# Sixteen output products in the last head's wide slots and the drain, with the attention output reloaded by token block

## The diff under test

Sixteen products of Wo, the first four output tiles (o 0 to 3) by four token blocks, become jobs of the slots: one in each of the last head's slots 11 to 15 and of the three slots after (token blocks 0 and 1), and eight in eight slots that are added (token blocks 2 and 3). The remaining 48 products keep their form. ao_dram is laid out by token block and aoT takes the layout of xnT, so that a block is loaded once the ternary products that read the same block are done: its first fourteen chunks (seven heads) in slots 8 to 11 of the last head, the last head's two chunks when that block's weighted sums are stored. The early products add y through four buffers of their own (ye) and are stored as they end. The loads of Wo's third and fourth parts move to the added slots.

```diff
--- before.py
+++ after.py
 NU = H * NT
-NSLOT = NU + 3
+NSLOT = NU + 11
+N_EARLY = 16
...
+    if NU - 5 <= s < NU + 3:
+        return ("O", (s - NU + 5) % 4, (s - NU + 5) // 4)
+    if NU + 3 <= s < NU + 11:
+        return ("O", (s - NU - 3) % 4, 2 + (s - NU - 3) // 4)
     if s >= NU:
...
 F_NO = {key: k for k, key in enumerate(F_LIST)}
+E_LIST = [key for key, _ in JOBS if key[0] == "O"]
+E_NO = {key: k for k, key in enumerate(E_LIST)}
 QP_NO = {key: k for k, key in enumerate(key for key, _ in JOBS if key[0] == "QP")}
...
     kp_dram = nc.dram_tensor("kp_dram", [H, T], BF16, kind="Internal").ap()
-    ao_dram = nc.dram_tensor("ao_dram", [2 * H, 128, T], BF16, kind="Internal").ap()
+    ao_dram = nc.dram_tensor("ao_dram", [4, 128, 2 * H, 512], BF16, kind="Internal").ap()
     y_dram = nc.dram_tensor("y_dram", [C, T], F32, kind="Internal").ap()
...
         yb = [over(f"yb{k}", 512, F32, "es0", 2048 * k) for k in range(NYB)]
+        ye = [over("ye0", 512, F32, "raw0"), xy[1], xy[2], xy[0]]
...
         d_ao = [sem(f"d_ao{k}") for k in range(2)]
-        d_aoT = [sem(f"d_aoT{k}") for k in range(H)]
+        d_aoA = [sem(f"d_aoA{k}") for k in range(4)]
+        d_aoB = [sem(f"d_aoB{k}") for k in range(4)]
+        d_ye = [sem(f"d_ye{k}") for k in range(4)]
+        d_eo = [sem(f"d_eo{k}") for k in range(4)]
         d_wo = [sem(f"d_wo{k}") for k in range(4)]
...
+            def load_heads(tb):
+                sp.wait_ge(p_job, JOB[("F", NCH - 1, tb)] + 1)
+                for k in range(2):
+                    sp.wait_ge(d_ao[k], 16 * 4 * (H - 1))
+                lo = tb * NCH * 512
+                sp.dma_start(out=aoT[:, lo:lo + 14 * 512].rearrange("p (c t) -> p c t", t=512),
+                             in_=ao_dram[tb][:, 0:14, :]).then_inc(d_aoA[tb], 16)
+            def load_last_head(tb):
+                for k in range(2):
+                    sp.wait_ge(d_ao[k], 16 * (4 * (H - 1) + tb + 1))
+                lo = (tb * NCH + 14) * 512
+                sp.dma_start(out=aoT[:, lo:lo + 2 * 512].rearrange("p (c t) -> p c t", t=512),
+                             in_=ao_dram[tb][:, 14:16, :]).then_inc(d_aoB[tb], 16)
+            def load_ye(k):
+                _, o, tb = E_LIST[k]
+                f = F_NO[("F", o, tb)]
+                if k == 0:
+                    sp.wait_ge(v_rp, 4 * len(ROPES))
+                elif k < 4:
+                    sp.wait_ge(d_y[k % 3], 16 * len([n for n in range(len(F_LIST)) if n % 3 == k % 3]))
+                else:
+                    sp.wait_ge(d_eo[k % 4], 16 * (k // 4))
+                sp.wait_ge(d_y[f % 3], 16 * (f // 3 + 1))
+                sp.dma_start(out=ye[k % 4][:],
+                             in_=y_dram[o * 128:(o + 1) * 128, tb * 512:(tb + 1) * 512]
+                             ).then_inc(d_ye[k % 4], 16)
             for s in range(NU + 2):
...
                     turn_p(s - 2)
+                if s in (NU - 8, NU - 7, NU - 6, NU - 5):
+                    load_heads(s - NU + 8)
+                if s == NU - 6:
+                    load_last_head(0)
+                if s == NU - 2:
+                    load_last_head(1)
+                if s == NU - 7:
+                    load_ye(0)
+                if s >= NU - 5:
+                    load_ye(s - NU + 6)
                 if s >= NU:
...
-            sp.wait_ge(p_job, JOB[F_LIST[-1]] + 1)
-            for h in range(H):
-                for k in range(2):
-                    sp.wait_ge(d_ao[k], 16 * 4 * (h + 1))
-                sp.dma_start(out=aoT[:, 2 * h * T:(2 * h + 2) * T].rearrange("p (c t) -> p c t", c=2),
-                             in_=ao_dram[2 * h:2 * h + 2].rearrange("c p t -> p c t")).then_inc(d_aoT[h], 16)
-            for k in range(3):
-                sp.wait_ge(d_y[k], 16 * len([f for f in range(len(F_LIST)) if f % 3 == k]))
+            load_last_head(2)
+            load_ye(8)
+            load_last_head(3)
+            for k in range(9, N_EARLY):
+                load_ye(k)
...
                 sp.wait_ge(d_pt[k], 16 * (NU // 4))
-            for n in range(64):
-                o, tb = n // 4, n % 4
+            for n in range(48):
+                o, tb = 4 + n // 4, n % 4
                 if n >= NYB:
...
                              ).then_inc(d_yb[n % NYB], 16)
+            for k in range(4):
+                sp.wait_ge(d_eo[k], 16 * (N_EARLY // 4))
             for k in range(NYB):
-                sp.wait_ge(d_out[k], 16 * len([n for n in range(64) if n % NYB == k]))
+                sp.wait_ge(d_out[k], 16 * len([n for n in range(48) if n % NYB == k]))
...
                              in_=xy[k % 3][:]).then_inc(d_y[k % 3], 16)
+            def store_early(k):
+                _, o, tb = E_LIST[k]
+                copied(gp, JOB[E_LIST[k]])
+                gp.dma_start(out=ap["OUTT"][o * 128:(o + 1) * 128, tb * 512:(tb + 1) * 512],
+                             in_=ye[k % 4][:]).then_inc(d_eo[k % 4], 16)
...
                     store_y(F_NO[main_job(s - 1)])
+                if s >= 1 and main_job(s - 1) and main_job(s - 1)[0] == "O":
+                    store_early(E_NO[main_job(s - 1)])
                 for h, g, half in weighed(s):
                     copied(gp, JOB[("OV", h, g, half)])
-                    gp.dma_start(out=ao_dram[2 * h + half][:, g * 512:(g + 1) * 512],
+                    gp.dma_start(out=ao_dram[g][:, 2 * h + half, :],
                                  in_=ao[half][:]).then_inc(d_ao[half], 16)
+                if s > NU + 2:
+                    if s == NU + 3:
+                        gp.wait_ge(p_s, NU)
+                        gp.wait_ge(p_job, JOB[("OV", H - 1, 3, 1)] + 1)
+                    load_wo(2 + (s - NU - 3) // 4, (s - NU - 3) % 4)
                 if s >= NU:
...
                     load_wo(0, qt - 4)
-            gp.wait_ge(p_s, NU)
-            gp.wait_ge(p_job, len(JOBS))
-            for n in range(64):
-                o, tb = n // 4, n % 4
+            store_early(N_EARLY - 1)
+            for n in range(48):
+                o, tb = 4 + n // 4, n % 4
                 gp.wait_ge(v_o, n + 1)
...
                              in_=yb[n % NYB][:]).then_inc(d_out[n % NYB], 16)
-                if n < 16 and n % 2 == 1:
-                    load_wo(2 + n // 8, n % 8 // 2)
...
+            def o_part(key, c0, c1):
+                _, o, tb = key
+                n = JOB[key]
+                if key == E_LIST[0]:
+                    pe.wait_ge(d_wo[0], 64)
+                if o == 0:
+                    pe.wait_ge(d_aoA[tb], 16)
+                    pe.wait_ge(d_aoB[tb], 16)
+                bank = open_job(n)
+                for c in range(c0, c1):
+                    m = pe.matmul(bank, wo[0][c // 8][:, (c % 8) * 512 + o * 128:(c % 8) * 512 + o * 128 + 128],
+                                  aoT[:, (tb * NCH + c) * 512:(tb * NCH + c + 1) * 512],
+                                  start=c == 0, stop=c == NCH - 1)
+                m.then_inc(p_job, 1)
             for s in range(NSLOT):
...
                 key = main_job(s)
-                part = f_part if key and key[0] == "F" else q_part
+                part = o_part if key and key[0] == "O" else f_part if key and key[0] == "F" else q_part
                 if key:
...
                               wo[o // 4][c // 8][:, (c % 8) * 512 + (o % 4) * 128:(c % 8) * 512 + (o % 4) * 128 + 128],
-                              aoT[:, c * T + tb * 512:c * T + (tb + 1) * 512],
+                              aoT[:, (tb * NCH + c) * 512:(tb * NCH + c + 1) * 512],
                               start=c == 0, stop=c == NCH - 1)
...
             pe.wait_ge(a_es, NU)
-            for n in range(len(JOBS) - 4, len(JOBS)):
-                copied(pe, n)
-            pe.wait_ge(d_wo[0], 64)
-            for c in range(NCH):
-                if c % 2 == 0:
-                    pe.wait_ge(d_aoT[c // 2], 16)
-                for n in range(8):
-                    o_mm(n // 4, n % 4, c)
-            for o in range(2, NT):
+            for o in range(4, NT):
                 if o % 4 == 0:
                     pe.wait_ge(d_wo[o // 4], 64)
+                if o == 5:
+                    for n in range(len(JOBS) - 4, len(JOBS)):
+                        copied(pe, n)
                 if o < NT - 1:
-                    pe.wait_ge(v_o, 4 * (o - 2) + 4)
+                    if o >= 6:
+                        pe.wait_ge(v_o, 4 * (o - 6) + 4)
                     for c in range(NCH):
...
                     for tb in range(4):
-                        pe.wait_ge(v_o, 4 * (o - 2) + tb + 1)
+                        pe.wait_ge(v_o, 4 * (o - 6) + tb + 1)
                         for c in range(NCH):
...
+            def o_copy(key):
+                n = JOB[key]
+                k = E_NO[key]
+                ve.wait_ge(d_ye[k % 4], 16 * (k // 4 + 1))
+                ve.wait_ge(p_job, n + 1)
+                ve.tensor_tensor(ye[k % 4][:], jbank(BANK[n]), ye[k % 4][:], ALU.add).then_inc(v_job, 1)
```

(5 more changed lines are left out.)

## What the kernel has to compute

```python
xn = _layernorm(x)
out = softmax(q @ k.T * scale, causal) @ v
geo_out = softmax(qp[..., :, None] * kp[..., None, :], causal) @ v
out = out + scales * (geo_out - out)
...
return x + out @ Wo + (xn @ q_weight.T + bias)
```

## Where the time went without the edit

| | |
|---|---|
| median of 3 executions | 1229.24 us (1221.65 to 1337.32) |
| profiled execution, slowest core (core 6) | span 1242.2 us |
| spans of the eight cores in it | 1211.2 to 1242.2 us |
| busy share of PE / DVE / ACT / POOL | 89% / 61% / 42% / 12% |
| chain that ended last, by engine | PE 71%, DMA 11%, DVE 7%, issue 6% |

### One profiled run, no edit

How to read it: one execution, slowest core, us unless ns; L and a number is a source line. 1 busy time by engine, 2 the same in 40 slices (tenths; PEclk the granted TensorE clock), 3 DMA queues, 4 the chain that set the end, 5 groups by cost and what they waited for, 6 DMA issues and landing times.

```text
span 1242.2 us, 18460 instructions; the slowest of 8 cores (1211.2 to 1242.2 us)
## 1 busy us (share of the span) xinstructions
PE 1105.3 (89%) x5416; PEld 513.5 (41%) x5416; DVE 755.3 (61%) x1685; ACT 525.5 (42%) x982; POOL 153.3 (12%) x285
## 2 busy tenths in 40 slices
PE   0699998999998989999989999988976589999996
PEld 0355543444444444444444444433432234444442
DVE  1576546787678678788778779759765702112111
ACT  0444423566366466566566566546644500000000
POOL 2000000101101111111111111110111002211111
PEclk9999998888889999999999999989988789999998
DMA  9945112957857986866986886994797397974551
GB/s 178 247 151 176 42 26 72 184 104 148 155 119 159 137 166 140 163 161 135 162 187 126 167 189 137 151 174 107 146 175 111 73 341 168 234 252 136 164 159 68
DMA packets 228258, 189.10 MB, mean 152 GB/s; under 512 B 184504, under 2 KB 184632, under 8 KB 226112
## 3 DMA queue, kind: packets, MB, share of 16 engines
q1 hardware_dynamic: 202144, 108.18, 41.7%
q0 software_dynamic: 26016, 79.74, 26.9%
HBM read 122.83 MB, written 41.98 MB: 133 GB/s over the span
## 4 chain that ended last, share of the span: by engine, by line
PE 71%; DMA 11%; DVE 7%; issue 6%; SPq 3%; ACT 2%; DVEq 0%; ACTq 0%; POOLq 0%; POOL 0%
PE ps_t L617 15%; PE ps_j L617 13%; PE ps_s L740 9%; PE ps_t L717 5%; PE ps_j L740 4%; PE ps_t L740 4%; PE ps_s L699 4%; PE ps_s L700 4%; PE ps_s L617 4%; DMA pt<-es 3%; DMA y_dram<-xy 3%; PE ps_s L603 3%; PE ps_j L717 2%; DMA xt<-X 2%; SPq L436 2%
## 5 line engine op out<-in xcount | busy, mean ns | idle before, releaser
L1057 ACT ACTIVATE es<-ps_s,nmx 128x128 bf16<-128x128 f32 (+15 forms) x128 | 149.1, 1165 | 218.9 <-DVE nmx L941 184.1
L941 DVE TENSOR_REDUCE nmx<-ps_s 128x1 f32<-128x128 f32 (+15 forms) x128 | 164.9, 1289 | 76.0 <-PE ps_s L702 75.9
L1045 ACT ACTIVATE eg<-kpb,nmg,qp 128x128 bf16<-128x128 bf16 (+14 forms) x120 | 148.7, 1239 | 75.4 <-DVE es L957 75.3
L699 PE MATMUL ps_s<-kT,qT 128*128 128x512 bf16 (+2 forms) x320 | 119.7, 374 | 50.5 <-ACT es L1057 48.6
L617 PE MATMUL ps_t<-xnT,qf 128*128 128x512 bf16 x512 | 123.0, 396 | 6.3 <-DMA qf<-tern 6.3
L617 PE MATMUL ps_j<-xnT,qf 128*128 128x512 bf16 x512 | 121.8, 393 | 0.1
L617 PE MATMUL ps_j<-xnT,wq 128*128 128x512 bf16 x480 | 117.3, 401 | 0.0
L700 PE MATMUL ps_s<-kT,qT 128*128 128x512 bf16 (+2 forms) x320 | 116.8, 377 | 0.0
L617 PE MATMUL ps_t<-xnT,wq 128*128 128x512 bf16 x480 | 114.6, 394 | 0.0
L957 DVE TENSOR_TENSOR es<-es,eg 128x128 bf16<-128x128 bf16 (+15 forms) x128 | 92.8, 725 | 13.7 <-DVE es L955 0.5
L968 DVE TENSOR_TENSOR yb<-ps_s,yb 128x512 f32<-128x512 f32 x32 | 20.2, 685 | 121.4 <-PE ps_s L740 116.5
(11 more groups left out here) (161 smaller groups left out, 1612.7 us busy)
## 6 DMA issues: line engine op xcount, KB each, us to landing
xt<-X SPq DMA_DIRECT2D x16, 1024.0 KB, 7.1
wf<-WF POOLq DMA_DIRECT2D x32, 512.0 KB, 6.8
xy<-XT SPq DMA_DIRECT2D x64, 256.0 KB, 4.7
y_dram<-xy POOLq DMA_DIRECT2D x64, 256.0 KB, 4.6
yb<-y_dram SPq DMA_DIRECT2D x64, 256.0 KB, 6.3
OUTT<-yb POOLq DMA_DIRECT2D x64, 256.0 KB, 3.8
wq<-WQ POOLq DMA_DIRECT2D x32, 256.0 KB, 9.4
ao_dram<-ao POOLq DMA_DIRECT2D x64, 128.0 KB, 3.3
```

The lines of the kernel that those rows point to most:

```text
L699: pe.matmul(o, q0, kT[:, k0:k0 + w], start=True, stop=False)
L941: ve.reduce_max(nmx[s % 2][:], ps_s[:, b0:b0 + (s % NT + 1) * 128], AX.X, negate=True).then_inc(v_mx, 1)
L1045: ac.activation(e[:, 0:kl - 128], kpb[h % 2][:, 0:kl - 128], AF.Exp, bias=nmg[:, s:s + 1], scale=qp[:, s:s + 1], accum_out=sm[:, 2:3])
L1057: ac.activation(es[s % 3][:, 0:kl], ps_s[:, b0:b0 + kl], AF.Exp, bias=nmx[s % 2][:], accum_out=sm[:, 0:1]).then_inc(a_es, 1)
```

## Timing with the edit

Change in run time: -1.0%.

The changed kernel takes 1215.64 us (median of 5 executions, 1215.18 to 1292.62) against 1229.49 us before (median of 5). The ratio is 0.9897, with a 95% interval of 0.9862 to 0.9932: 1.0% faster, which counts as the same by the 2% bound. The forecast was 1210 us with a range of 1198 to 1226.

A forecast was written before the change was run, and what follows sets the result against it. The prediction took the softmax chain to set the pace up to the drain's end and TensorE alone to bound the dense output stage; 24.4 + 3 - 8 is about 19 us, 1229 - 19 = 1210 us, range 1198 to 1226.

The forecast's parts named there:

- seven products would fit in idle time and bring 24.4 us: Last head's slots 11 to 15 and two of the drain: seven products at 3.49 us each leave the end, 24.4 us.
- a warmer clock about 3 us: TensorE's clock, together with no bubble before the first output product, may add about 3 us of gain.
- the bubble: TensorE's gap before the first output product; its removal and a warmer clock together may add about 3 us.
- they should hardly grow: Softmax slots: a product can run while maximum (about 2.0 us) and exponential are made, so a slot hardly grows.
- VectorE's additions would cost something: VectorE gets seven additions ahead of its maxima; their cost is part of the 8 us taken back.
- the loads, the additions and the last head's reload would give back 8 us: Around slots 8 to 11: 7 MB of loads, seven additions and the wait for the last head's reload, 8 us together.
- The forecast's strongest way to the other side: Each of four loads holds transposes, exponentials and weighted sums some 8 us, eating the 27 us and more: 1234 us.
- the two warnings: In the transposes' queue: 1 MB took 13.1 us to land, and one wait for transposes cost 12.3 us at 935 us.
- in the same queue as the transposes: 7 MB of attention output come in during slots 8 to 11 through the transposes' queue; part of the 8 us.

## Review

### Why the prediction was nearly right, and where it was short

A yardstick is used here: the time from the maximum of the last head's tenth unit (a unit is one head by 128 query rows) to the end of the last output product, median over the cores of one profiled execution. A unit's join is VectorE's sum of its two softmaxes, which a DMA then transposes for the weighted sum of the values. The yardstick was 284.5 us before and is 272.2 us with the change, 12.3 less; the whole kernel went from 1229.49 to 1215.64 us.

**The main cause.** Moving seven products ahead of the last weighted sums took 27.1 us off the dense stage behind them (223.9 to 196.8 us), and the reload of the attention output, 1792 KB for each of four token blocks, now made while the softmax slots still run, took 13.3 us back: with one chunk loaded in place of fourteen, and the same matmuls, the yardstick was 258.9 us instead of 272.2. Every core of that run (258.0 to 266.2 us) lies below every core of the changed kernel (271.5 to 278.3 us). By ratio of whole kernels to the kernel before it is 0.9793 against 0.9897, or 1.0%, some 13 us; there the intervals overlap a little (0.9707 to 0.9879 and 0.9862 to 0.9932), so the yardstick carries the proof. Before the change these loads ran beside dense output products, and no product waited for them.

**That seven products would fit in idle time and bring 24.4 us, and a warmer clock about 3 us.** Right for the dense stage. Seven products at the measured 13.81 us for 64 matmuls (from the start of one such group to the next) are 24.2 us, and 2.9 us of the 27.1 remain; TensorE's two waits there before were 1.4 and 1.2 us on core 0, so most of the 2.9 us is the bubble and not the clock. In the slots the forecast was that they should hardly grow. Where no large load was under way they shrank: the three steps from the thirteenth to the sixteenth unit went from 21.5 to 18.5 us, with TensorE's granted clock at 0.96 to 1.00 instead of 0.80 to 0.86 on core 0 (down to 0.66 on core 6). This gain of 3.0 us comes on top of the 27.1. After the last unit the products were not free: from the last join to the last weighted sum it was 13.1 us before, 17.2 us with the change, 16.3 us with the change and one chunk loaded, and 13.1 us again with the products moved behind.

**That VectorE's additions would cost something.** Little: the steps that got shorter have an addition in each. One shows, after the last maximum, where the time to the last join went from 8.8 to 9.4 us and an addition takes 0.68 us. With one chunk loaded the yardstick was 284.5 - 258.9 = 25.6 us below the kernel before, so the added products and additions, with what the faster slots gave back, cost 27.1 - 25.6 = 1.5 us.

**That the loads, the additions and the last head's reload would give back 8 us.** This is the term that was mis-sized: it measured 27.1 - 12.3 = 14.8 us, net of what the faster slots gained, and 13.3 us of it hang on the bytes of the four large loads. The forecast had 19 us of gain and the kernels gave 13.8; that the range held it owes something to its width, for the term was off by nearly its own size. The forecast's strongest way to the other side, the loads holding the transposes for 8 us each and so eating the whole gain (1234 us), named what did happen, at about half that price. The rows behind the estimate had the two warnings, 13.1 us for a 1 MB load to land and a 12.3 us wait for transposes just where the loads go, but it weighed them by feel, and the 13.1 us are the median of eight loads issued together, while a load of 1792 KB landed in 11.0 us in the slots. The DMA engines were already full where the first loads go: on core 0 of the kernel before the share was 1.26 and 1.02 from 910 to 930 us, and 0.51 and 0.33 from 930 to 950 us, where the last two go.

**How the bytes cost.** Four readings agree.

- On core 0 of the changed kernel the first output product waits until 946.7 us for the 256 KB that complete its block, which land 12.34 us after issue; the step from the twelfth to the thirteenth unit grows from 5.5 to 16.0 us.
- With that small load issued ahead of the large one, the product's wait on core 6 was 0.7 us and the yardstick 269.9 us, only 2.3 less: the exponentials now waited for a transpose that took 12.96 us.
- With the loads spread to later slots the early wait vanished (5.5 us for that step) and the last transposes landed after 14.42 us instead of some 4; yardstick 274.9 us.
- With the loads early but all products behind the last weighted sums, the two steps from the tenth to the twelfth unit were as slow as with the products (16.4 against 16.6 us, 10.5 before) and the yardstick was 292.3 us, 7.8 above the kernel before. So 7.8 us of the cost need no waiting product.

**That the loads cost by standing in the transposes' queue.** The prediction said "in the same queue as the transposes", and made that the danger. Their standing in that queue is not what makes them cost. With the large loads issued by GpSimd, a transpose in SyncE's queue still took 23.00 us to issue on core 0, and the yardstick rose to 292.0 us; spread over the slots in GpSimd's queue they gave 279.0 us (275.6 us on cores 0 to 3, two of the others being far out), and the last transposes landed after 13.60 us. Every placement that was tried kept the cost or raised it, but for 2.3 us; only fewer bytes took it away. What the loads and the transposes share is the DMA engines, whose share of busy time was 0.99 to 1.13 from 920 to 950 us on core 0 of the changed kernel. That the bytes cost is shown; that they do so by filling these engines is the reading that fits all six runs, and no run isolates it. The Trainium skill has this as a rule: "DMA: Bandwidth & Descriptors", section "Issuing engines are not separate DMA queues", says that transfers started by different engines run on the same 16 DMA engines and interleave, so that several issuers save only issue time. The two runs with GpSimd agree in that the other queue brought nothing back (292.0 and 279.0 us against 272.2). The same page of the Trainium skill, section "Specifications", puts the HBM limit of one core at about 358 GB/s. The fullest stretch of core 0 moved 346 GB/s, from 930 to 940 us, but the ten us before it moved 246 GB/s at a DMA share of 1.13, so that limit does not explain the whole stretch.

**What stays open.** How the excess of the first GpSimd run (292.0 against 272.2 us) divides between its three loads issued within 10 us, the transpose's issue of 23.00 us and the last head's store that stood in GpSimd's queue (15.35 us to land) wasn't separated. Nor was it tried whether a reload of some chunks only, with the rest left for the dense stage, would keep the overlap for fewer bytes in the slots.

### What to carry to other kernels

Work moved into idle slots of one engine brings its operands' traffic along, and that traffic meets what the DMA engines already do in the same slots: look at the DMA share there, not only at TensorE's, before the gain is booked. Here 7 MB moved from a stage that did not wait for them into one where small urgent transfers (transposes, a store and its reload) are on the path, and about half of the 27 us went back. When no order, place or queue of the same transfers gives back more than a few us, and a run with fewer bytes does, the bytes are the cause. Free slots alone do not help either: spread to where the DMA share had been low, the loads met the last transposes, which nothing else covers.

### What the runs showed of the hardware that was not expected

- Filling idle slots of TensorE made the softmax chain itself faster: 7.2 to 5.9 us for the step from the thirteenth to the fourteenth unit on core 0, with the clock at 0.96 to 1.00 instead of 0.80 to 0.86. With the same early loads and the products moved behind the last weighted sums that step took 7.8 us (median of the cores), so it is the products that shorten it.
- The issue of a DMA transpose by SyncE takes mostly 1.2 to 1.9 us in the quiet part of the slots, and 5.7 to 8.3 us three times in a row beside the 1792 KB loads on core 0 of the changed kernel (up to 10.4 us with the loads spread, and 8.24 and 23.00 us with them in GpSimd's queue): SyncE is held at the issue, and so is all that it would issue next.
- 1792 KB landed in 11.0 us when SyncE issued it, in 22.9 us when GpSimd issued three of the four loads within 10 us, and in 11.1 us when GpSimd issued them spread over the slots (core 0, the four loads' median): the bunching fits the difference, not the issuing engine.
- The DMA share can be full with few bytes moving: 0.91 at 53 GB/s from 950 to 960 us, and 1.09 at 346 GB/s from 930 to 940 us (core 0, GpSimd's queue and the changed kernel).
